# Two mixture-of-experts routers: weights standing in the array, tokens streaming, logits turned back per batch

## The chip, the cores and the metric

The kernel runs on one core of a Trainium2 chip. The metric is the device time of one execution in microseconds (us), and lower is better. TensorE (PE in the profile; its weight loads are PEld), VectorE (DVE), ScalarE (ACT), GpSimd (POOL) and SyncE (SP) each work through a program of their own in order and meet at semaphores.

## The reference

Two transformer layers run one behind the other on x of 4 batches x 512 tokens x 512 columns, all in fp32. Each layer has an adaptive layer norm, an attention, a second norm, and a mixture of 8 experts of which every token takes 2. What matters here is how a token finds its experts:

```
layer 0:  logits = xt @ gate_w                       # (2048, 512) @ (512, 8)
          probs  = softmax(logits);  top_p, top_i = top_k(probs, 2)
layer 1:  logits = einsum('bsh,he->bse', x, Wr)      # (4, 512, 512) with (512, 8)
          probs  = softmax(logits);  topk_w, topk_idx = top_k(probs, 2);  topk_w /= sum(topk_w)
```

Here xt and x are the outputs of each layer's second norm. The chosen experts get the tokens, their results are weighted and added, and in layer 0 a shared expert runs over all tokens as well.

## The kernel before

A batch is 512 tokens, that is TB = 4 tiles of P = 128 tokens; the 512 columns are KC = 4 chunks of 128. `RouterPass` (L956 on) makes the logits of one batch in each call, and each layer has one: four batches, so eight passes in all. One pass goes over the four tiles. TensorE turns a tile's four chunks with transposes against the identity into one half of `t_psum` (L992). ScalarE copies the half into `h_t` (L1005). TensorE multiplies: for each chunk the turned tile (128 columns by 128 tokens) is the stationary operand and the router's weight chunk (128 x 8) is streamed (L983), so the tile's logits lie with the tokens on the partitions, 128 x 8, in `l_psum`. TensorE turns tile i+1 before it multiplies tile i, and two halves of `t_psum` and of `h_t` alternate. At the end of a batch ScalarE copies the 128 x 32 logits of the four tiles into `logits` (L1007) and raises `logits_taken`. In fp32 each matmul of L983 appears in the trace as two weight loads and two matmuls, so a tile has 8 pairs.

The passes stand at written-out places in each engine's program; there is no planner.

- Layer 0, batches 0 and 1, before the experts (`project_and_experts0`, L1488 on): TensorE projects the attention's output tile by tile (`project`, L1476), runs the pass of batch 0 behind ten of these tiles, projects two more, turns the first two chunks of the shared expert's input (`turn`, L1378), projects the last four, turns the other two chunks, and runs the pass of batch 1. `turn(..., c=0)` waits until the pass of batch 0 has had its tiles taken (L1364), because `turn` writes the PSUM banks that the router's `t_psum` uses; chunk 0 goes into `hb[:, 2]` and chunk 1 into `hb[:, 1]`. ScalarE runs `router.scalar(act, 0)`, then the root and centering of the norm of batch 1, the copies of the turned input, `router.scalar(act, 1)`, then root (L904) and centering (L918) of batch 2.
- Layer 0, batches 2 and 3, inside the shared expert (the first call of `body`): TensorE alternates `hidden(a)` (L1385 to L1387: 12 matmuls for 512 tokens) and `output(a)` (L1424 to L1426: 12 more), and has the pass of batch 2 behind `output(1)`, that of batch 3 behind `output(6)` (L1441, L1443). For every chunk of weights ScalarE copies the high part of w2 (L1541) and POOL subtracts it from the whole (L1324); `output` waits for that. ScalarE's copy of the next w2 chunk stands behind its part of the pass. The branch of an expert (`hidden(0, None)`) has a stationary operand of 32 columns.
- Layer 1, one pass for each batch (`attention1_and_routing`, `body`, L2172 on): TensorE turns the probabilities of batch b (L2177), multiplies the context (L2182), turns and scores batch b+1 (L2146, L2166), and runs the pass of batch b. ScalarE's order behind `router.scalar(act, b)` is the first products of the combination of batch b+2 where there is one (L1870), then the copies of the turned probabilities of batch b+1 (L2218). VectorE's sums (L1878) need these products, and its subtraction of the largest logit (L1946) needs `logits_taken`.

The weights of the attention's modulation (L159) are multiplied with a stationary operand of 4 columns and 512 columns streamed.

Of the kernel before, what the change touches and what calls it, by code (L numbers as in the profile page):

```python
# [14 lines left out]
P = 128  # L15
# [3 lines left out]
TB = S // P  # L19
# [3 lines left out]
E = 8  # L23
# [35 lines left out]
class Core:  # L59


    def __init__(self, nc, stack, ins, out):
        self.nc, self.stack, self.ins, self.out, self.sems = nc, stack, ins, out, {}
        self.x = None
        self.ident = self.sb("ident", [P, P])
        self.passed = self.sem("waits_passed")
        self.eps = self.sb("eps", [P, 1])

        self.early_mean, self.early_rstd = (self.sb(f"early_{n}", [P, EARLY * TB]) for n in ("mean", "rstd"))
        self.mod_rows = nc.dram_tensor("mod_rows", (2, 6, B, D), F32, kind="Internal").ap()  # L70
        self.h_rows0 = nc.dram_tensor("h_rows0", (T, D), F32, kind="Internal").ap()
        self.shared_out = nc.dram_tensor("shared_out", (T, D), F32, kind="Internal").ap()
        self.dispatch = nc.dram_tensor("dispatch0", (E * REGION, D), F32, kind="Internal").ap()
        self.expert_out = nc.dram_tensor("expert_out0", (E * REGION, D), F32, kind="Internal").ap()


        self.dispatch1 = nc.dram_tensor("dispatch1", (E * T + SPARE * P, D), F32, kind="Internal").ap()
        self.qk_parts = nc.dram_tensor("qk_parts", (QUADS, B, 4, P, S), F32, kind="Internal").ap()
        self.v_rows = nc.dram_tensor("v_rows", (B, P, TB, D), F32, kind="Internal").ap()
# [26 lines left out]
class Modulation:  # L106
# [19 lines left out]
    def place(self, buf, row):  # L126
        first, g = self.spot[row]
        return buf[first:first + B, g % self.BANKS, :]
# [827 lines left out]
class RouterPass:  # L956


    def __init__(self, k, st, name, w_name, norm, logits, before=0, banks=None, place=None):

        self.k, self.norm, self.logits, self.w_name, self.before = k, norm, logits, w_name, before
        self.w_loaded = k.sem(f"{name}_w_loaded")
        place = place or (lambda n, *shape: k.sb(f"{name}_{n}", [P, *shape], stack=st))
        self.w = place("w", KC, E)
        self.h_t = place("h_t", 2, KC, P)
        self.t_psum, self.l_psum = banks or (k.ps(f"{name}_t_psum", [P, 2, KC, P], st),
                                             k.ps(f"{name}_l_psum", [P, TB, E], st))
        self.t_full, self.t_taken, self.tile_routed, self.logits_taken = (
            k.sem("router_t_full"), k.sem("router_t_taken"), k.sem("router_tile_routed"), k.sem("router_logits_taken"))

# [6 lines left out]
    def tensor(self, pe, b):  # L977
        pe.wait_ge(self.w_loaded, 16)

        def logits_of(i):  # L980
            pe.wait_ge(self.t_taken, self.count(b, i + 1))
            for c in range(KC):
                mm = pe.matmul(self.l_psum[:, i, :], self.h_t[:, i % 2, c, :], self.w[:, c, :],  # L983
                               start=(c == 0), stop=(c == KC - 1))
            mm.then_inc(self.tile_routed, 1)

        for i in range(TB):
            pe.wait_ge(self.norm.h_ready, self.norm.count(b, i + 1))

            pe.wait_ge(self.t_taken, self.count(b, max(i - 1, 0)))  # L990
            for c in range(KC):
                mm = pe.transpose(self.t_psum[:, i % 2, c, :], self.norm.h_tile(b, i)[:, c * P:(c + 1) * P], self.k.ident[:, :])  # L992
            mm.then_inc(self.t_full, 1)
            if i == 0:
                pe.wait_ge(self.logits_taken, self.before + b)
            else:
                logits_of(i - 1)
        logits_of(TB - 1)

    def scalar(self, act, b):  # L1000
        for i in range(TB):
            act.wait_ge(self.t_full, self.count(b, i + 1))

            act.wait_ge(self.tile_routed, self.count(b, max(i - 1, 0)))
            act.copy(self.h_t[:, i % 2, :, :], self.t_psum[:, i % 2, :, :]).then_inc(self.t_taken, 1)  # L1005
        act.wait_ge(self.tile_routed, self.count(b, TB))
        act.copy(self.logits[:, bass.ds(b * TB, TB), :], self.l_psum[:, :, :]).then_inc(self.logits_taken, 1)  # L1007

    def wait_h_free(self, dve, b):

# [43 lines left out]
def project_and_experts0(k, ctx_t, wproj, logits, routing):  # L1054
# [38 lines left out]
    with ExitStack() as st:  # L1093
        def sb(n, shape, dtype=F32):
# [24 lines left out]
        y = k.ps("e0_y", [P, 5, D], st)  # L1119
# [2 lines left out]

        router = RouterPass(k, st, "r0", "gate_w", norm, logits, banks=(
            hb[:, 1:3, :].rearrange("p a (c n) -> p a c n", c=KC),
            y[:, 4, 0:TB * E].rearrange("p (t e) -> p t e", t=TB)))
        cp = y[:, 4, :].rearrange("p (a n) -> p a n", a=2)
        early_shared = [norm.h[:, :, :], x_raw[:, 0:TB, :], norm.h[:, :, :]]
        early_rows = [late_rows, spare_rows]
# [10 lines left out]
        place = total  # L1139
# [13 lines left out]
        def splits(v):  # L1153

            return 4 * v if isinstance(v, int) and v < FIRST else 5 * v - FIRST
# [45 lines left out]
        with nc.Block() as block:  # L1201
# [154 lines left out]
            def _(pe):  # L1356
                def turn(v, tiles, c, first=False):


                    before = splits(v)  # L1360
                    if c == 0:
                        pe.wait_ge(x_loaded, 16 * v + 16)
                        if first:
                            pe.wait_ge(router.t_taken, TB)  # L1364
                    elif c in (None, 1):

                        if not first:
                            pe.wait_ge(gelu_done, 2 * STEPS * v)
                    else:

                        pe.wait_ge(xt_split, before + c - 1)
                    if c is None:
                        for n in range(KC):
                            mm = pe.transpose(hb[:, 0, n * P:(n + 1) * P], x_raw[:, 4, n * P:(n + 1) * P], k.ident[:, :])
                        mm.then_inc(xt5_full, 1)
                    else:
                        for t in range(4):
                            mm = pe.transpose(hb[:, 2 - c % 2, t * P:(t + 1) * P],  # L1378
                                              x_raw[:, t, c * P:(c + 1) * P], k.ident[:, :])
                        mm.then_inc(xt_full, 1)  # L1380

                def body(v, w, tiles, after):
# [72 lines left out]
                    def last_steps(used):  # L1455
                        hidden(STEPS - 1, 0, used)
                        if isinstance(v, int) and v == 0:
                            count()
                        if not after:
                            output(STEPS - 2, 1, used)  # L1460
                            output(STEPS - 1, 0, used, last=True)
                            return
                        turn(v + 1, after[1], 0)
                        output(STEPS - 2, 1, used, {1: [1], 3: [None] if after[1] == 5 else []})
                        output(STEPS - 1, 0, used, {0: [2], 2: [3]}, last=True)
# [27 lines left out]
                for c in (0, 1):  # L1493
                    turn(0, 4, c, first=True)
# [1128 lines left out]
def program(nc, ins, out):  # L2623
    with ExitStack() as stack:
        k = Core(nc, stack, ins, out)
        routing = Routing(k, "route", stack)
        tile_expert = k.sb("tile_expert", [P, 3, TILES1], I32)
        logits = k.sb("logits", [P, NT, E])

        k.x = k.sb("x_resid", [P, NT, D])  # L2630
        with ExitStack() as ctx_stack:

            ctx_t = k.sb("ctx_t", [P, QUADS, B, S], stack=ctx_stack)
            wproj = k.sb("wproj_sb", [P, KC, D], stack=ctx_stack)
            with ExitStack() as first_stack:
                first_stacks = k.sb("a0_first_stacks", [P, 2, 4, S], F32R, stack=first_stack)
                project_qkv(k, ctx_t, wproj, first_stacks)
                k.retire("q_", "mod_", "ln1_")
                attention0(k, ctx_t, wproj, first_stacks)
            k.retire("a0_", "x_", "zero_")  # L2640
            project_and_experts0(k, ctx_t, wproj, logits, routing)
        k.retire("p_", "rt0_", "r0_", "e0_")
        with ExitStack() as weight_stack:
            weights = Experts1Weights(k, weight_stack)
            weights.place_gate_up(weight_stack)
            attention1_and_routing(k, routing, logits, weights, tile_expert)
            experts1(k, weights, tile_expert)
        combine_to_output(k, routing)
# [59 lines left out]
```

## Time and profile before

| | us |
|---|---|
| median of 3 runs | 2517.76 |
| lowest and highest run | 2516.69, 2523.09 |
| the profiled execution, its own time | 2531.68 |
| its span, first to last instruction | 2530.0 |
| TensorE matmul busy in it | 2272.0 |
| VectorE, ScalarE, GpSimd busy in it | 1182.8, 742.0, 676.7 |

The profile is of one execution. Busy time counts compute instructions alone; a matmul's end is modelled, and matmuls overlap the weight loads and one another, so a busy TensorE need not be working at its peak. PEclk is the share of full speed that TensorE's clock was granted: 1.00 is 2.4 GHz, 0.50 is 1.2 GHz. In a row of the timeline, square brackets hold the idle time before the group and, behind the arrow, what ended it.

### The profile page before, as it was taken

Reading aid. Unit: us, or ns where it says so; the run is one execution under the profiler, and the core shown is the slowest. Engines: PE = TensorE matmul, PEld = TensorE weight load, DVE = VectorE, ACT = ScalarE, POOL = GpSimd, SP = SyncE. Lnnn points to the kernel's source line nnn. Section 1 sums busy time; section 2 is a strip of 40 time slices with the busy share of each in tenths; the row PEclk is TensorE's granted clock in tenths of the full one; section 3 lists DMA queues with packets and bytes.
Section 4 is the critical chain, followed back from the end, with each engine's and each line's share of the span. In section 5 each row is a group of like instructions: output and inputs, shape, how many; then the busy total and the mean of one; then the engine's idle time right before and its main releaser. Section 6 shows DMA issues by size and latency. Waiting matters only on the chain. (4 is left out here: it accounts for less than half of the span.)

```text
span 2530.0 us, 30699 instructions
## 1 busy us (share of the span) xinstructions
PE 2272.0 (90%) x10175; PEld 1640.1 (65%) x10176; DVE 1182.8 (47%) x1942; ACT 742.0 (29%) x1287; POOL 676.7 (27%) x572
## 2 busy tenths in 40 slices
PE   6997999898999999999999999999968875999970
PEld 4664444356877788888788898878745543566640
DVE  3343888566565443435544333444755852111114
ACT  4223666423322222222322222222223221121211
POOL 1002666543124411112222111212630412000016
PEclk8998999998999999999999999999988886999995
DMA  6546766232235533333344333334634315212225
GB/s 258 200 157 169 216 189 160 87 109 73 116 142 180 186 144 151 109 155 143 144 160 142 152 120 124 133 141 160 230 88 148 108 46 220 94 66 66 65 76 179
DMA packets 115839, 354.60 MB, mean 140 GB/s; under 512 B 9680, under 2 KB 10064, under 8 KB 99280
## 3 DMA queue, kind: packets, MB, share of 16 engines
q1 hardware_dynamic: 92320, 284.64, 32.9%
q0 software_dynamic: 16080, 54.28, 5.9%
q10 hardware_dynamic: 7360, 14.68, 1.5%
q8 instruction: 43, 0.70, 0.1%
q14 instruction: 36, 0.29, 0.0%
HBM read 236.43 MB, written 117.00 MB: 140 GB/s over the span
## 5 line engine op out<-in xcount | busy, mean ns | idle before, releaser
L1324 POOL TENSOR_TENSOR e_w_lo<-e_w_raw,e_w_hi 128x512 fp32r<-128x512 f32 x192 | 262.8, 1369 | 945.9 <-ACT e_w_hi L1541 944.4
L1385 PE MATMUL e_h<-e_x_hi,e_w_hi 128*128 128x512 f32 (+1 forms) x1024 | 366.3, 358 | 28.6 <-DVE e_w_lo L1652 16.5
L1387 PE MATMUL e_h<-e_x_hi,e_w_lo 128*128 128x512 f32 (+1 forms) x1024 | 363.4, 355 | 0.0
L1386 PE MATMUL e_h<-e_x_lo,e_w_hi 128*128 128x512 f32 (+1 forms) x1024 | 363.4, 355 | 0.0
L1662 DVE CAST e_g_hi<-e_g_raw 128x640 fp32r<-128x640 f32 (+1 forms) x192 | 98.6, 513 | 551.7 <-ACT e_g_raw L1533 551.2
L1424 PE MATMUL e_y<-e_w_hi,e_g_hi 128*128 128x512 f32 x832 | 330.3, 397 | 2.7 <-POOL e_w_lo L1324 2.5
L1425 PE MATMUL e_y<-e_w_lo,e_g_hi 128*128 128x512 f32 x832 | 324.8, 390 | 0.0
L1426 PE MATMUL e_y<-e_w_hi,e_g_lo 128*128 128x512 f32 x832 | 324.3, 390 | 0.0
L1533 ACT ACTIVATE e_g_raw<-e_h,e_b_sb 128x512 f32<-128x512 f32 (+1 forms) x256 | 155.9, 609 | 461.4 <-PE e_h L1387 450.2
L1385 PEld LDWEIGHTS e_h<-e_x_hi,e_w_hi 128*128 128x128 f32 x1024 | 196.3, 192 | 61.1 <-issue 14.6
L1541 ACT ACTIVATE e_w_hi<-e_w_raw 128x512 fp32r<-128x512 f32 x192 | 121.3, 632 | 371.9 <-PE e_y L1426 365.1
L1386 PEld LDWEIGHTS e_h<-e_x_lo,e_w_hi 128*128 128x128 f32 x1024 | 196.2, 192 | 22.6
L1387 PEld LDWEIGHTS e_h<-e_x_hi,e_w_lo 128*128 128x128 f32 x1024 | 195.9, 191 | 21.4
L2459 PE MATMUL e_gu_psum<-e_wgu,e_xt 128*128 x624 | 199.2, 462 | 0.9 <-ACT e_xt L2509 0.9
L634 POOL TENSOR_TENSOR a_prob_sums<-a_prob 128x512 f32<-128x512 f32 x128 | 160.4, 1282 | 94.2 <-ACT a_prob L771 94.2
L1424 PEld LDWEIGHTS e_y<-e_w_hi,e_g_hi 128*128 128x128 f32 x832 | 156.6, 188 | 34.8 <-issue 4.7
L1426 PEld LDWEIGHTS e_y<-e_w_hi,e_g_lo 128*128 128x128 f32 x832 | 156.3, 188 | 33.7
L1425 PEld LDWEIGHTS e_y<-e_w_lo,e_g_hi 128*128 128x128 f32 x832 | 156.7, 188 | 28.4
L771 ACT ACTIVATE a_prob<-a_scores_t 128x512 f32<-128x512 f32 x256 | 142.4, 598 | 86.7 <-PE a_scores_t L669 81.6
L796 DVE TENSOR_REDUCE a_max<-a_scores 128x2 f32<-128x1024 f32 x120 | 141.4, 1216 | 55.6 <-PE a_scores L654 55.1
L2459 PEld LDWEIGHTS e_gu_psum<-e_wgu,e_xt 128*128 128x128 f32 x624 | 116.1, 191 | 69.9 <-issue 20.6
L1664 DVE TENSOR_TENSOR e_g_lo<-e_g_raw,e_g_hi 128x640 fp32r<-128x640 f32 (+1 forms) x192 | 156.0, 813 | 6.6
(308 smaller groups left out, 3096.9 us busy)
## 6 DMA issues: line engine op xcount, KB each, us to landing
e_w_raw<-in_w SPq DMA_DIRECT2D x96, 1024.0 KB, 6.9
dispatch<-e_bproj SPq DMA_DIRECT2D x8, 4096.0 KB, 18.0
qk_parts<-a_parts SPq DMA_DIRECT2D x16, 1024.0 KB, 4.3
ctx_t<-in_wmod SPq DMA_DIRECT2D x12, 1024.0 KB, 8.2
e_wgu<-in_wgu SPq DMA_DIRECT2D x8, 1408.0 KB, 17.2
a_stacks<-qk_parts SPq DMA_DIRECT2D x20, 512.0 KB, 7.6
dispatch<-zero_rows POOLq DMA_DIRECT2D x10, 1024.0 KB, 11.3
ctx_t<-dispatch SPq DMA_DIRECT2D x8, 1280.0 KB, 7.9
```

What stands on the lines that cost most here:

```text
L634: pool.tensor_tensor(sums[:, p, a, :], prob[:, 2 * p, a, :], prob[:, 2 * p + 1, a, :], ALU.add).then_inc(summed, 1)
L771: act.activation(prob[:, t, a, :], scT[:, n % 2, :], ACT.Exp, scale=NORM).then_inc(p_ready, 1)
L1324: pool.tensor_tensor(w2l[:, c % 2, :], w2_raw[:, c // GROUP % 2, c % GROUP, :], w2h[:, c % 2, :].bitcast(F32), ALU.subtract).then_inc(w2_s ...
L1385: pe.matmul(out, wh[:, c, :], xh[:, c, rows], start=(c == 0), stop=False)
L1386: pe.matmul(out, wh[:, c, :], xl[:, c, rows], start=False, stop=False)
L1387: mm = pe.matmul(out, wl[:, c, :], xh[:, c, rows], start=False, stop=(c == KC - 1))
L1424: pe.matmul(y[:, t, :], sh, wh, start=False, stop=False)
L1425: pe.matmul(y[:, t, :], sh, wl, start=False, stop=False)
L1426: mm = pe.matmul(y[:, t, :], sl, wh, start=False, stop=last)
L1533: act.activation(dst[:, rows], hb[0:width, i, 0:n], ACT.Gelu, bias=bias).then_inc(gelu_done, 2 // len(parts))
L1664: dve.tensor_tensor(lo, raw, hi.bitcast(F32), ALU.subtract).then_inc(g_split, 1)
L2459: mm = pe.matmul(pgu[:, 2 * p + which, 0:INNER], xt[:, p, c, :], w, start=(c == 0), stop=(c == KC - 1))
```

## The change

The logits' matmul has its operands exchanged: the router's weight chunk (128 x 8) is loaded as the stationary operand and the 128 tokens of the turned tile are streamed. The logits of a tile so come out with the 8 experts on the partitions, 8 x 128, and the four tiles of a batch fill one PSUM bank as 8 x 512. Behind the last tile ScalarE copies the 8 x 512 into a new buffer `l_t`, TensorE waits for that copy and turns it back with four transposes of 8 x 128 into the first half of `t_psum`, and ScalarE copies the 128 x 32 from there into `logits` as before. Since the turned logits lie in `t_psum`, the wait for the earlier batch's `logits_taken` moves ahead of the first transposes of a pass, and in layer 0 the second chunk of the first `turn` now waits for the logits of batch 0.

```diff
@@ RouterPass.__init__
-                                             k.ps(f"{name}_l_psum", [P, TB, E], st))
+                                             k.ps(f"{name}_l_psum", [P, TB * P], st))
+        self.l_t = place("l_t", TB * P)
+        self.turned = self.t_psum[:, 0, 0, 0:TB * E].rearrange("p (t e) -> p t e", t=TB)
+        self.l_copied, self.l_turned = k.sem("router_l_copied"), k.sem("router_l_turned")
@@ RouterPass.tensor
-                mm = pe.matmul(self.l_psum[:, i, :], self.h_t[:, i % 2, c, :], self.w[:, c, :],
+                mm = pe.matmul(self.l_psum[0:E, i * P:(i + 1) * P], self.w[:, c, :], self.h_t[:, i % 2, c, :],
                                start=(c == 0), stop=(c == KC - 1))
...
             pe.wait_ge(self.t_taken, self.count(b, max(i - 1, 0)))
+            if i == 0:
+                pe.wait_ge(self.logits_taken, self.before + b)
             for c in range(KC):
                 mm = pe.transpose(self.t_psum[:, i % 2, c, :], ...
             mm.then_inc(self.t_full, 1)
-            if i == 0:
-                pe.wait_ge(self.logits_taken, self.before + b)
-            else:
+            if i > 0:
                 logits_of(i - 1)
         logits_of(TB - 1)
+        pe.wait_ge(self.l_copied, self.before + b + 1)
+        for i in range(TB):
+            mm = pe.transpose(self.turned[:, i, :], self.l_t[0:E, i * P:(i + 1) * P], self.k.ident[0:E, 0:E])
+        mm.then_inc(self.l_turned, 1)
@@ RouterPass.scalar
         act.wait_ge(self.tile_routed, self.count(b, TB))
-        act.copy(self.logits[:, bass.ds(b * TB, TB), :], self.l_psum[:, :, :]).then_inc(self.logits_taken, 1)
+        act.copy(self.l_t[0:E, :], self.l_psum[0:E, :]).then_inc(self.l_copied, 1)
+        act.wait_ge(self.l_turned, self.before + b + 1)
+        act.copy(self.logits[:, bass.ds(b * TB, TB), :], self.turned).then_inc(self.logits_taken, 1)
@@ project_and_experts0: the banks of layer 0's router; turn
-            y[:, 4, 0:TB * E].rearrange("p (t e) -> p t e", t=TB)))
+            y[:, 4, :]))
...
-                        if not first:
+                        if first:
+                            pe.wait_ge(router.logits_taken, 1)
+                        else:
                             pe.wait_ge(gelu_done, 2 * STEPS * v)
```

## Rows read from the trace of the kernel before

**Rows 1.** The head of the page.

```profile
span 2530.0 us, 30699 instructions
```

**Rows 2.** Timeline of layer 0's first pass: start us, us, engine, line, operation.

```profile
519.48 7.89 PE L1476 MATMUL e_y<-wproj_sb,ctx_t 128*128 128x512 f32 x18
...
528.48 1.06 PE L983 MATMUL e_y<-r_w,r_h_t 128*128 128x8 f32 x8 [0.24 <-ACT r_h_t L1005]
...
531.04 1.91 PEld L983 LDWEIGHTS e_y<-r_w,r_h_t 128*128 128x128 f32 x16
...
533.09 0.18 ACT L1007 COPY logits<-e_y 128x32 f32<-128x32 f32 x1 [1.15 <-PE e_y L983]
```

**Rows 3.** Timeline, router pass of layer 1's batch 1, and VectorE behind it.

```profile
1999.03 1.88 PE L983 MATMUL r_l_psum<-e_wgu,a_r_h_t 128*128 128x8 f32 x8 [4.64 <-ACT a_r_h_t L1005]
...
2007.56 0.18 ACT L1007 COPY logits<-r_l_psum 128x32 f32<-128x32 f32 x1 [2.63 <-PE r_l_psum L983]
...
2008.47 2.74 DVE L1878 SCALAR_TENSOR_TENSOR e_wgu<-e_wgu,route_weight 128x512 f32<-128x512 f32 x4 [7.95 <-ACT e_wgu L1870]
```

**Rows 4.** Stretches: length, busy PE, PEld, DVE, ACT, POOL, then PEclk, DMA share, GB/s.

```profile
533.00:536.40 3.40, 3.40 (x6) 1.34 (x6) 3.22 (x11) 0.48 (x2) 0.00 (x0) 0.51 0.91 161
...
574.00:576.00 2.00, 0.23 (x1) 0.27 (x2) 0.35 (x1) 1.99 (x3) 2.00 (x3) 1.00 0.00 0
...
1914.00:1916.00 2.00, 1.23 (x6) 0.86 (x5) 0.00 (x0) 1.17 (x2) 0.00 (x0) 0.64 1.05 246
```

**Rows 5.** Streams behind which the clock is higher: one line's instructions, two timeline rows.

```profile
L159 PE MATMUL mod_psum<-ctx_t,c_t_silu x16: 593/1057/1057, 12.1 to 17.8; 128*4 128x512 f32 x16
...
568.25 0.61 PE L1385 MATMUL e_h<-e_x_hi,e_wd_hi 128*32 128x512 f32 x1
...
1911.65 3.38 PE L2177 MATMUL a_psum<-ident,a_prob 128*128 128x128 f32 x16 [3.80 <-DVE a_prob L2250]
```

**Rows 6.** Small operations: two timeline rows and one line's instructions.

```profile
19.93 0.79 PEld L448 LDWEIGHTS mod_cols_psum<-ident,mod_rows_sb 4*128 4x128 f32 x8 [2.64 <-issue]
...
575.03 0.59 ACT L1533 ACTIVATE e_branch_g_raw<-e_h 32x512 f32<-32x512 f32 x1
...
L1385 PE MATMUL e_h<-e_x_hi,e_wd_hi x8: 309/309/328, 888.9 to 892.0; 128*32 128x320 f32 x8
```

**Rows 7.** Timeline, the router passes of layer 0's batches 1, 2 and 3.

```profile
560.10 1.68 PE L983 MATMUL e_y<-r_w,r_h_t 128*128 128x8 f32 x8 [0.24 <-ACT r_h_t L1005]
...
568.52 0.30 ACT L904 ACTIVATE n_sd<-n_mean_var,eps 128x4 f32<-128x4 f32 x1
...
594.58 1.06 PE L983 MATMUL e_y<-r_w,r_h_t 128*128 128x8 f32 x8 [0.24 <-ACT r_h_t L1005]
...
599.93 0.77 PE L1385 MATMUL e_h<-e_x_hi,e_w_hi 128*128 128x512 f32 x1
...
602.51 1.28 POOL L1324 TENSOR_TENSOR e_w_lo<-e_w_raw,e_w_hi 128x512 fp32r<-128x512 f32 x1 [18.73 <-ACT e_w_hi L1541]
...
604.99 0.40 PE L1424 MATMUL e_y<-e_w_hi,e_g_hi 128*128 128x512 f32 x1
...
631.65 1.06 PE L983 MATMUL e_y<-r_w,r_h_t 128*128 128x8 f32 x8 [0.24 <-ACT r_h_t L1005]
...
641.92 0.56 PE L1424 MATMUL e_y<-e_w_hi,e_g_hi 128*128 128x512 f32 x1
```

**Rows 8.** Timeline, the router passes of layer 1's batches 0, 2 and 3.

```profile
1947.51 1.06 PE L983 MATMUL r_l_psum<-e_wgu,a_r_h_t 128*128 128x8 f32 x8 [1.38 <-ACT a_r_h_t L1005]
...
1954.19 0.19 ACT L1007 COPY logits<-r_l_psum 128x32 f32<-128x32 f32 x1 [2.63 <-PE r_l_psum L983]
...
2060.25 0.19 ACT L1007 COPY logits<-r_l_psum 128x32 f32<-128x32 f32 x1 [2.63 <-PE r_l_psum L983]
...
2064.48 16.23 PE L2182 MATMUL a_psum<-a_prob_t,a_h_t 128*128 128x512 f32 x32 [0.77 <-ACT a_prob_t L2218]
...
2091.11 1.94 PE L992 MATMUL r_t_psum<-ident,e_wgu 128*128 128x128 f32 x8 [10.01 <-issue]
```

## The prediction

> **What bounds the kernel now.** The page comes first: the profiled execution spans 2530.0 us [rows 1] and took 2531.68 us by its own time, 13.9 above the median of 2517.76 of the three runs shown (2516.69 to 2523.09). My sum is made against the profiled execution, and its difference is then taken off the median. A change within 0.3% (7.5 us, so 2510.2 to 2525.3) is about what a measurement of this kernel can't tell from none.
>
> Then the timeline of the first router pass (layer 0, batch 0) [rows 2]. The reader is to see that a pass is a short relay between TensorE and ScalarE: 4.61 us go by from the first logits matmul (528.48) to the copy of the finished logits (533.09), and TensorE's queue hardly stops. The last 16 weight loads take 1.91 us, so a pair of weight load and 8-column matmul takes about 0.115 us. A pair streams 8 columns and loads 128: nearly all of its time is loading.
>
> Then the granted clock by stretches [rows 4]. Behind this pass it reads 0.51 (its level of 1.2 GHz) for 3.4 us while TensorE is busy in all of it, and it reads 0.50 during or behind each of the eight passes. The same pass in layer 1, batch 1, takes 8.53 us from 1999.03 to 2007.56 [rows 3]. What ran before the clock fell was loads of 128 columns with 8 columns streamed behind each.
>
> Last, who waits for a pass. Behind layer 1's batch 1 VectorE sat idle for 7.95 us until ScalarE's next products [rows 3], which in ScalarE's order stand right behind the logits copy. So ScalarE carries a late router into VectorE. In the experts of layer 0 the passes of batches 2 and 3 stand in TensorE's own stream, which is dense there.
>
> **The swap.** Of each tile the 4 products (8 pairs in the trace) remain, with 8 columns loaded and 128 streamed. Eighteen matmuls of 512 columns in this type take 7.89 us [rows 2], 0.43 each, so 128 columns take 0.107. The pair goes from 0.115 to 0.107: 32 pairs in a pass give 0.25 us, which I count as nothing. New are switches of the array between a 128-column and an 8-column stationary, 8 in a pass. The nearest row is the branch's 32-column matmuls between 128-column ones: the slowest, the first of a run, took 328 ns where the rest took 309 [rows 6]. At 0.02 us each this is 0.15 in a pass, 1.2 in all; the ends are 0 and 0.05 each.
>
> The Trainium skill, TensorEngine Tiling (Array Packing), section Key Properties, says that a change of the tiling mode drains TensorE. By that rule every switch would cost a drain, and the sum would come to about -2 (the third rival below, priced from rows); the row just read shows no drain of that size.
>
> **The end of a batch.** ScalarE now copies 8x512 out of PSUM, TensorE turns it in 4 transposes, ScalarE copies the 128x32 as before. The 8x512 copy lies between 0.18 (the 128x32 copy [rows 2]) and 0.59 (a 32x512 read from PSUM [rows 6]); I take 0.59, as its length is the same. Eight transposes of 4x128 load in 0.79 us [rows 6], so four take 0.4, with the last one's end 0.5, and 0.9 at 1.2 GHz. With handovers of 0.05 to 0.1 the logits come 1.3 us later at the high clock and TensorE goes on 1.4 us later, 1.7 at the low one. This is all on the path where the pass is: behind TensorE's new wait stand the projections (batch 0), the hidden matmuls of the shared expert (batches 1 to 3) and, in layer 1, the next transposes of the probabilities; ScalarE waits half a microsecond for the turn with its next root or products queued behind.
>
> **Waits that cost nothing.** The wait ahead of the second turn of layer 0 stands behind two whole projections, some 7 us of matmuls (16 times 0.43), while the logits copy comes about 1.5 us after the pass. The wait for the earlier batch's logits, moved ahead of the first transposes, is met a whole batch before. No DMA, no POOL or SP instruction is moved; SP's only wait on the logits is at the last expert.
>
> **The clock** is what decides. Three rows show by which streams it rises. Sixteen matmuls with a 4-column stationary and 512 columns streamed began at 1057 ns each, and the last took 593, from 12.1 to 17.8 [rows 5]. The branch's 32-column stationary started at 0.50 at 568.25 and the clock reads 1.00 from 574 on [rows 4, 5]. Sixteen transposes from 1911.65 ran at the low clock, 3.38 us, and the stretch from 1914 reads 0.64, so that it rose near 1915.4 [rows 4, 5]. So a narrow stationary with a long stream lifts the clock, 3.8 to 5.7 us after it begins; I take 4.7. The new pass streams 128 columns in every matmul but the last four. I expect it to hold the high clock where it begins at it, and to win it back 4.7 us into the pass where it doesn't.
>
> **The sum**, pass by pass:
> - Layer 0, batch 0: the projections ran 3.4 us at half speed behind the pass [rows 4] and now don't, 1.7 back against 1.4 paid: -0.3.
> - Batch 1: first logits at 560.10, copied at 560.10 + 4.6 + 1.3 = 566.0, so ScalarE's root starts at 566.4 where it was at 568.52 [rows 7]: -2.1. Behind it stand the centering, POOL's scaling and VectorE's shift.
> - Batch 2: logits at 594.58 + 5.9 = 600.5, 0.4 later; ScalarE's table load, its w2 copy and POOL's subtraction (602.51 + 1.28 [rows 7]) end at 604.2. TensorE resumes at 594.58 + 5.8 = 600.4 and has its hidden matmuls done at 603.0 (they took 5.06 at half speed, 599.93 to 604.99), then waits for POOL, which is late next: -0.8.
> - Batch 3: TensorE resumes at 631.65 + 5.8 = 637.4, hidden done at 640.1 against 641.92 [rows 7]: -1.8.
> - Layer 1, batch 0: 1947.51 to 1954.19 [rows 8] becomes 5.9: -0.8.
> - Batches 1 and 2: 4.7 at half speed, the other 3.7 halved, and 1.3 make 7.9 against 8.53: -0.6 each.
> - Behind batch 2 no products stand on ScalarE. From the logits copy (2060.25) to the context matmuls (2064.48) [rows 8] it waited for transposes at half speed; four copies of 0.59, as in [rows 6], and the logits copy are 2.6 of these 4.2: -1.6. The 32 context matmuls took 16.23 and at 0.43 each take 13.8: -2.4.
> - Batch 3: starts cold at 2091.11 [rows 8] and took some 10.2; 4.7 plus half of 5.5 plus 1.3 is 8.75: -1.5.
>
> Together -12.5, with the switches -11.3: 2517.8 - 11.3 = 2506.5 us. Where the shared expert runs TensorE-bound and where VectorE works without a break in layer 1, a shift at the pass is carried on and not eaten.
>
> **Rivals.**
> 1. The clock doesn't answer. An 8-column stationary uses one column in sixteen of the array; if its stream counts as little as the old one did, nothing is won back and every pass pays its end of batch: 1.4 to 1.5 in batches 0, 2 and 3 of layer 0, 1.8 in layer 1's batch 0, and 2.2 in the four passes at 1.2 GHz (1.7, with a streamed pair no cheaper there and its switches). That is +15, 2533 us. For it speaks that no row has 8 columns alone: the 4-column rows had two groups side by side. Against it speak both rows of narrow streams. It decides from the first pass on: 0.50 at the stretch behind it. Chance 0.12.
> 2. The clock is held but not won back, because the pass's transposes don't count and break up its streams. Then layer 0 gives its 5.0 and layer 1's batch 0 its 0.8; the other three passes pay 2.2 each and the 4.0 behind batch 2 are gone: with the switches of all passes +2, 2520 us, no change. The row of 16 transposes speaks against it. Chance 0.09. The Trainium skill, TensorE: Matmul & The Clock Gate, section Part 4: PE-mode transpose, says that transposes don't count as busy for the clock; by that rule it would come out this way, and the trace, where the clock rose right behind 3.38 us of nothing but transposes, disagrees.
> 3. The clock works, but half of it is lost: the switches cost 0.15 each (8 x 8 x 0.15 = 9.6, about what a matmul outlasts its successor's start), or VectorE's and POOL's waits hold batches 1 of both layers and the stretch behind batch 2. Either leaves -2 to -6, some 2514 us, no change. The 0.02 of the row is against the first; that POOL already takes 1.3 of batch 2's gain is for the second. Chance 0.14.
>
> That the swap itself does what it says is sure, but it isn't worth anything by itself: 0.115 against 0.107.
>
> **How the numbers follow.** My forecast has 0.65. Its own range is -6 to -17 (clock back after 3.8 or 5.7 us, 0.5 either way in each of three passes; 0.3 or 1.3 us for the end of a batch; the 4.0 behind batch 2 kept or lost): 2501 to 2512. Some 0.55 of its 0.65 pass 0.3%, and the third rival adds 0.04; so faster 0.59, slower 0.14 (rival 1 and part of rival 2), same 0.27. The range for 8 in 10 takes in rivals 2 and 3 and leaves out rival 1: 2500 to 2522.
>
> **What would show it.** Right: the stretch behind layer 0's batch 0 reads 1.00; a pass of layer 0's batch 3 is followed by expert matmuls at the short duration at once; the clock rises inside the passes of layer 1's batches 1, 2 and 3; the context matmuls behind batch 2 take near 13.9. Wrong: 0.5 behind the first pass, or a pass of 10 us in layer 1, or the first matmul behind each narrow run much longer than its neighbours. ScalarE's 8x512 copy much over 0.59, or more than 1.5 us between the last logits matmul and the next stage's first, would mean that the end of a batch is mis-sized.

## The result and the profile after

The changed kernel took 2515.65 us (median of 12 runs, 2512.61 to 2520.34); the kernel before, in 12 runs, 2522.56 (2505.35 to 2528.17). The ratio is 0.9971, 95% interval 0.9958 to 0.9984: faster by 0.29%, 7.3 us (4.0 to 10.6). The profiled execution took 2520.34 us. Its page's head:

```profile
span 2518.7 us, 30778 instructions
```

So the two profiled spans differ by 11.3 us [rows 1], the same as the forecast's sum, and the medians by 6.9, over a third less. That the spans fit so well is in part luck: the execution of before was 9.1 us over the median of these 12 runs and above all of them, that of after 4.7 over its own. Most of what follows is about that gap.

The pass of layer 0's batch 3 in the changed kernel (timeline: start, us, engine, line, operation; in brackets the idle time ahead of it and who ended it):

```profile
624.87 1.04 PE L999 MATMUL e_h<-ident,n_h 128*128 128x128 f32 x8
...
626.14 1.04 PE L987 MATMUL e_y<-r_h_t,r_w 128*8 128x128 f32 x8 [0.24 <-ACT r_h_t L1014]
...
628.67 0.42 PEld L999 LDWEIGHTS e_h<-ident,n_h 128*128 128x128 f32 x4 [0.22 <-issue]
...
629.26 1.62 PEld L987 LDWEIGHTS e_y<-r_h_t,r_w 128*8 128x8 f32 x16 [0.17 <-issue]
629.26 1.91 PE L987 MATMUL e_y<-r_h_t,r_w 128*8 128x128 f32 x16
...
631.21 0.57 ACT L1016 COPY r_l_t<-e_y 8x512 f32<-8x512 f32 x1 [1.26 <-PE e_y L987]
...
631.84 0.41 PE L1006 MATMUL e_h<-ident,r_l_t 8*128 8x8 f32 x4 [0.67 <-ACT r_l_t L1016]
...
632.18 0.50 PE L1398 MATMUL e_h<-e_x_hi,e_w_hi 128*128 128x512 f32 x1
632.28 0.19 ACT L1018 COPY logits<-e_h 128x32 f32<-128x32 f32 x1 [0.50 <-PE e_h L1006]
...
635.07 0.39 PE L1437 MATMUL e_y<-e_w_hi,e_g_hi 128*128 128x512 f32 x1
```

The reader is to see the new end (copy, four turns, copy, then the shared expert's hidden matmuls), a gap of 0.17 to 0.22 us in the weight loads at each change between the 128-column and the 8-column stationary, and the expert's first second-layer product (L1437) 8.93 us after the first logits matmul. In the trace of before that stretch took 10.27 us (631.65 to 641.92) [rows 7]. Two stretches of the changed kernel, behind the passes of batches 0 and 3 (length, then PE, PEld, DVE, ACT, POOL busy, the granted clock, DMA share, GB/s):

```profile
533.60:537.00 3.40, 3.40 (x10) 1.62 (x9) 1.84 (x9) 1.75 (x4) 0.00 (x0) 1.00 1.01 277
...
632.20:637.60 5.40, 5.40 (x25) 4.44 (x25) 3.69 (x6) 1.41 (x3) 1.29 (x1) 1.00 0.36 118
```

The clock reads 1.00 (2.4 GHz) where it read 0.51 before [rows 4]. In layer 1:

```profile
1993.88 1.88 PE L987 MATMUL r_l_psum<-a_r_h_t,e_wgu 128*8 128x128 f32 x8 [4.66 <-ACT a_r_h_t L1014]
...
1996.73 1.88 PE L987 MATMUL r_l_psum<-a_r_h_t,e_wgu 128*8 128x128 f32 x8
...
1999.39 1.91 PE L987 MATMUL r_l_psum<-a_r_h_t,e_wgu 128*8 128x128 f32 x16
...
2002.41 0.19 ACT L1018 COPY logits<-r_t_psum 128x32 f32<-128x32 f32 x1 [0.50 <-PE r_t_psum L1006]
...
2003.33 2.74 DVE L1891 SCALAR_TENSOR_TENSOR e_wgu<-e_wgu,route_weight 128x512 f32<-128x512 f32 x4 [7.96 <-ACT e_wgu L1883]
...
2054.42 0.19 ACT L1018 COPY logits<-r_t_psum 128x32 f32<-128x32 f32 x1 [0.50 <-PE r_t_psum L1006]
...
2057.20 13.97 PE L2195 MATMUL a_psum<-a_prob_t,a_h_t 128*128 128x512 f32 x32 [0.92 <-ACT a_prob_t L2231]
...
2081.56 1.94 PE L999 MATMUL r_t_psum<-ident,e_wgu 128*128 128x128 f32 x8 [10.00 <-issue]
...
2090.06 0.19 ACT L1018 COPY logits<-r_t_psum 128x32 f32<-128x32 f32 x1 [0.50 <-PE r_t_psum L1006]
```

Batch 1 begins at the low clock: eight matmuls take 1.88 us. Its last sixteen take 1.91, half as long each: the clock rose inside the pass. The 32 context matmuls behind batch 2 take 13.97 us (16.23 before [rows 8]), and batch 3 takes 8.50 from its first transpose to its logits copy. Before it took 10.29, from 2091.11 [rows 8] to this copy:

```profile
2101.40 0.18 ACT L1007 COPY logits<-r_l_psum 128x32 f32<-128x32 f32 x1 [2.63 <-PE r_l_psum L983]
```

**Where the time of these two traces came from.** Distances between events that both have, in us, worked out from such rows (for before [rows 2, 3, 7, 8]; W is the first second-layer product behind a pass):

```
layer 0                              before   after   change
first logits, batch 0 to batch 1      31.62   31.55    -0.07
batch 1 to batch 2                    34.48   31.48    -3.00
batch 2 to batch 3                    37.07   35.54    -1.53
batch 3 to W                          10.27    8.93    -1.34
layer 1
first logits, batch 0 to batch 1      51.52   50.55    -0.97
batch 1 to batch 3's transposes       92.08   87.68    -4.40
batch 3's transposes to logits copy   10.29    8.50    -1.79
```

Together -13.1; the span shows -11.3, so 1.8 was given back outside these stretches; where is not shown.

### The profile page after: what moved, and what is told of

Its sections match the earlier page's. It is cut to its first block and busy times, and to the rows that moved or that the text cites. A ratio compares the mean times of both kernels' runs of the same rounds, so it can differ in the third digit from the quotient of the medians.

```text
span 2518.7 us, 30778 instructions
## 1 busy us (share of the span) xinstructions
PE 2245.8 (89%) x10207; PEld 1605.9 (64%) x10208; DVE 1184.6 (47%) x1942; ACT 746.9 (30%) x1295; POOL 678.2 (27%) x572
## 5 line engine op out<-in xcount | busy, mean ns | idle before, releaser
L1437 PE MATMUL e_y<-e_w_hi,e_g_hi 128*128 128x512 f32 x832 | 329.8, 396 | 2.7 <-POOL e_w_lo L1335 2.5
L1437 PEld LDWEIGHTS e_y<-e_w_hi,e_g_hi 128*128 128x128 f32 x832 | 156.3, 188 | 34.5 <-issue 4.7
```

What stands on the lines that cost most here:

```text
L1437: pe.matmul(y[:, t, :], sh, wh, start=False, stop=False)
```

## The experiments

Each ratio is against the kernel before, timed in the same session on the same chip (there 2521.4 us, 2512.36 to 2532.14 in 29 runs, for the first four; 2521.4 in 18 for the next; 2523.01 in 16 for the last two).

**1. The kernel before, unchanged (no edit).**

> The kernel before, unchanged. Question: the two profiled executions differ by 11.4 us, and the passes alone by some 13, while the medians differ by 6.9. Theory: where TensorE's low stretches fall, and how long they last, differs from execution to execution of one and the same kernel, and the profiled execution of before had more of them than the median. Then the runs spread over 15 us or more, and their times fall as their mean granted clock rises, by some 8 us for 0.01 of clock (11.4 us for 0.939 to 0.952 in the two traces); this profile again shows 0.5 in or behind each of the eight passes. Rival: the spread is DMA or the first stage of layer 0, and does not go with the clock; then the gain in the passes is the same in every execution and the rest of the profile has to differ.

Measured: 2521.33 us (2511.52 to 2528.06), ratio 1.0002 (0.9984 to 1.0019), profiled span 2515.7, clock 0.943. The spread of 16.5 us is as expected. The two runs of the lowest clock (0.938) took 2527 and 2528, the two of the highest (0.943) 2517 each: with the clock on the whole (the fastest, 2511.52, had 0.942), but some 20 us for 0.01, more than twice what I expected. The part on the eight passes fell, and that is the finding. Stretches of this execution, the first behind batch 0, the next two from the first logits matmul to W in layer 0's batches 2 and 3, the last layer 1's batch 1:

```profile
533.00:536.40 3.40, 3.40 (x6) 1.70 (x7) 3.25 (x10) 0.48 (x2) 0.00 (x0) 0.53 0.90 131
...
591.90:599.20 7.30, 7.27 (x53) 6.79 (x54) 0.78 (x4) 3.92 (x7) 0.28 (x1) 1.00 0.00 0
625.80:633.10 7.30, 7.25 (x53) 6.76 (x54) 0.49 (x1) 2.47 (x5) 1.29 (x1) 1.00 0.78 325
1985.10:1993.60 8.50, 8.50 (x41) 8.50 (x42) 1.45 (x4) 1.58 (x4) 5.03 (x5) 0.50 0.52 200
```

Batches 2 and 3 of layer 0 ran at 1.00 throughout, with the old 8-column stream. And at 1.00 the old pass is the shorter one (timeline of batch 3):

```profile
624.57 1.03 PE L992 MATMUL e_h<-ident,n_h 128*128 128x128 f32 x8
...
625.85 1.06 PE L983 MATMUL e_y<-r_w,r_h_t 128*128 128x8 f32 x8 [0.24 <-ACT r_h_t L1005]
...
628.51 1.90 PE L983 MATMUL e_y<-r_w,r_h_t 128*128 128x8 f32 x16
...
630.26 0.48 PE L1385 MATMUL e_h<-e_x_hi,e_w_hi 128*128 128x512 f32 x1
...
633.10 0.39 PE L1424 MATMUL e_y<-e_w_hi,e_g_hi 128*128 128x512 f32 x1
```

First logits matmul to W: 7.25 us, against 8.93 with the swap and 10.27 in the first profile of before.

**2. The changed kernel, unchanged (no edit).**

> The changed kernel, unchanged, beside the others of this call. Theory: its spread is under 10 us, because its passes no longer lose the clock, whatever the execution; ratio to the kernel before 0.997 (0.995 to 0.999). Layer 0's four passes show 1.00 throughout. Rival: its low stretches in the passes come back in this profile, so that their absence in the first was chance.

Measured: 2515.73 us (2508.55 to 2519.02), ratio 0.9971 (0.9955 to 0.9988), profiled span 2511.3, clock 0.952. The spread is 10.5 us against 16.5, a little over the expected 10. Batches 2 and 3 took 8.88 and 8.93 to W, to a hundredth what they took in the first profile. "1.00 throughout" missed once: inside batch 1 the clock fell, as this stretch shows, and the way from batch 1 to batch 2 took 32.23 instead of 31.48.

```profile
559.10:562.50 3.40, 3.40 (x17) 1.96 (x15) 3.26 (x6) 0.86 (x2) 0.00 (x0) 0.50 0.00 0
```

So the swapped pass loses the clock less often, not never.

**3. The clock without the swap.** The tokens stand as before; the eight weight columns are streamed sixteen times over.

```
-    k.ps(f"{name}_l_psum", [P, TB, E], st)
+    k.ps(f"{name}_l_psum", [P, TB, P], st)
-    mm = pe.matmul(self.l_psum[:, i, :], self.h_t[:, i % 2, c, :], self.w[:, c, :],
+    mm = pe.matmul(self.l_psum[:, i, :].rearrange("p (a e) -> p a e", e=E), self.h_t[:, i % 2, c, :],
+                   self.w[:, c:c + 1, :].broadcast_to([P, P // E, E]),
-    act.copy(self.logits[:, bass.ds(b * TB, TB), :], self.l_psum[:, :, :]).then_inc(self.logits_taken, 1)
+    act.copy(self.logits[:, bass.ds(b * TB, TB), :], self.l_psum[:, :, 0:E]).then_inc(self.logits_taken, 1)
```

The second turn of layer 0 also waits for the first logits, as in the changed kernel, since the whole bank is now written.

> The clock without the swap: the orientation of before (a tile of tokens stands, the weights stream), but the 8 weight columns are streamed sixteen times over, 128 columns a matmul, into 128 columns of PSUM of which the copy takes 8; no turn at a batch's end. Theory (it is the columns streamed that hold the clock, and which operand stands does not matter): the passes run at the high clock as in the changed kernel, a pair takes about 0.13 us, as in the transposes, and the logits come 1.2 us earlier than in the changed kernel in each pass; 7 to 11 us under the changed kernel, so 2505 to 2509, ratio to before 0.993 to 0.996. Rival (the orientation itself holds the clock): 0.5 behind the passes as before, the time of before or up to 5 us more, 2520 to 2528.

Measured: 2501.55 us (2500.16 to 2507.35, 6 runs), ratio 0.9931 (0.9908 to 0.9954). The rival falls; the gain over the changed kernel is 14 us, more than the 7 to 11 expected. The same pass, and the stretch behind batch 0:

```profile
619.21 1.03 PE L993 MATMUL e_h<-ident,n_h 128*128 128x128 f32 x8
...
620.49 1.16 PE L983 MATMUL e_y<-r_w,r_h_t 128*128 128x128 f32 x8 [0.24 <-ACT r_h_t L1006]
...
623.14 1.91 PEld L983 LDWEIGHTS e_y<-r_w,r_h_t 128*128 128x128 f32 x16
623.25 2.00 PE L983 MATMUL e_y<-r_w,r_h_t 128*128 128x128 f32 x16
...
625.00 0.48 PE L1388 MATMUL e_h<-e_x_hi,e_w_hi 128*128 128x512 f32 x1
...
627.83 0.39 PE L1427 MATMUL e_y<-e_w_hi,e_g_hi 128*128 128x512 f32 x1
```

```profile
528.70:532.10 3.40, 3.40 (x10) 1.50 (x9) 3.22 (x11) 0.48 (x2) 0.00 (x0) 1.00 0.88 145
```

128 streamed columns cost 0.10 us a pass over 8 (5.79 against 5.69 from the first transpose to the next stage, 7.34 against 7.25 to W): the last sixteen loads take 1.91 us here as in the old pass [rows 2], and sixteen matmuls 2.00 against 1.90. The clock behind batch 0 reads 1.00 where it read 0.51 and 0.53. It was not held everywhere: in batch 1 of layer 0 it fell to 0.50 in this form too, as is shown under "All sights".

**4. The end of a batch twice.** In the changed kernel the copy to `l_t`, the four turns and the copy to the logits are done twice, each with its waits (ScalarE's side; TensorE's four turns stand in the same loop).

```
+        for again in range(2):
             act.copy(self.l_t[0:E, :], self.l_psum[0:E, :]).then_inc(self.l_copied, 1)
-            act.wait_ge(self.l_turned, self.before + b + 1)
+            act.wait_ge(self.l_turned, 2 * (self.before + b) + again + 1)
-            act.copy(self.logits[:, bass.ds(b * TB, TB), :], self.turned).then_inc(self.logits_taken, 1)
+            mm = act.copy(self.logits[:, bass.ds(b * TB, TB), :], self.turned)
+        mm.then_inc(self.logits_taken, 1)
```

> The changed kernel with the end of a batch done twice: the 8x512 copy, the four turns and the 128x32 copy are repeated in each of the eight passes. Theory: an end costs 1.3 us on the path in each pass: 8 to 11 us over the changed kernel, 2524 to 2527, ratio to before 1.000 to 1.002. Rival (the end hides behind other work, as VectorE or POOL are late anyway): 0 to 4 us over the changed kernel, 2516 to 2520.

Measured: 2526.48 us (2519.78 to 2537.41), ratio 1.0028 (1.0011 to 1.0045): 10.8 us over the changed kernel's median, as the theory said. The ratio lies over the expected 1.000 to 1.002, and by the two ratios (1.0028 and 0.9971) the second end costs some 14 us. Batch 3 of layer 0 shows the second end:

```profile
636.74 0.57 ACT L1018 COPY r_l_t<-e_y 8x512 f32<-8x512 f32 x1 [1.26 <-PE e_y L987]
637.37 0.41 PE L1007 MATMUL e_h<-ident,r_l_t 8*128 8x8 f32 x4 [0.67 <-ACT r_l_t L1018]
637.81 0.18 ACT L1020 COPY logits<-e_h 128x32 f32<-128x32 f32 x1 [0.50 <-PE e_h L1007]
637.89 0.57 ACT L1018 COPY r_l_t<-e_y 8x512 f32<-8x512 f32 x1
638.52 0.41 PE L1007 MATMUL e_h<-ident,r_l_t 8*128 8x8 f32 x4 [0.74 <-ACT r_l_t L1018]
638.96 0.18 ACT L1020 COPY logits<-e_h 128x32 f32<-128x32 f32 x1 [0.50 <-PE e_h L1007]
...
641.75 0.39 PE L1440 MATMUL e_y<-e_w_hi,e_g_hi 128*128 128x512 f32 x1
```

1.15 us a repeat (636.74 to 637.89), eight times 9.2, and the kernel became longer by that or more. It isn't hidden.

**5 and 6. The swap in one layer alone.** A flag of the router chooses the form by layer (`before == 0` for layer 0 alone, `before > 0` for layer 1 alone); the old form ends ahead of the turn. For layer 1 alone, the second turn of layer 0 has no wait on the logits either, as in the kernel before.

```
+        self.swapped = before == 0
...
+                if self.swapped:
+                    mm = pe.matmul(self.l_psum[0:E, i * P:(i + 1) * P], self.w[:, c, :], self.h_t[:, i % 2, c, :],
+                else:
+                    mm = pe.matmul(self.plain[:, i, :], self.h_t[:, i % 2, c, :], self.w[:, c, :],
...
+        if not self.swapped:
+            return
```

> The swap in layer 0's router alone; layer 1's stands as before. Theory (in layer 0 the old passes lose the clock in some executions and keep it in others, so the swap there wins about 6 us in the one and loses some 4 in the other, as in the two profiles of before): no change on the median, -3 to +2 us, ratio to before 0.999 to 1.001. Rival (as forecast, the clock falls behind every old pass): -5 us, ratio 0.998.

> The swap in layer 1's router alone; layer 0's stands as before. Theory: nearly the whole gain of the changed kernel is here, since batches 1 to 3 of layer 1 begin at the low clock in every execution: -5 to -8 us, ratio to before 0.997 to 0.998, and the spread of the runs stays as wide as that of before (over 12 us), as layer 0's passes still draw their clock by lot. Rival (half of it in each layer): -3 to -4 us, ratio 0.9985. The profile's layer 0 is a third sight of the old passes.

Measured: layer 0 alone 2519.28 us (2514.76 to 2526.58), ratio 0.9989 (0.9977 to 1.0002), -2.8 us (-5.8 to +0.5). Layer 1 alone 2513.07 us (2502.69 to 2517.68, 7 runs), ratio 0.9961 (0.9944 to 0.9979), -9.8 us (-14.1 to -5.3), with a spread of 15 us as expected. Layer 0's figure lies in the theory's range, but its interval does not exclude the rival's -5. Layer 1's lies outside the theory's -5 to -8 (2521.4 less 2513.07, the medians' own difference, is 8.3), though its interval takes in most of that. That most of the gain is layer 1's holds; the sum of both (-12.6) is more than both at once gave (-7.3), within what these intervals leave open.

**7 and 8. The kernel before, two more looks (no edit).**

> The kernel before once more, for the clock of layer 0's four passes alone. Theory: batches 0 and 1 show 0.5 behind or in the pass as in both profiles so far; batches 2 and 3, which showed 0.5 in one profile and 1.00 in the other, show either. Rival: one of the two profiles was an exception, and all further ones look like the other.

> The same as the run ahead of it, a fourth sight: either picture in batches 2 and 3 of layer 0, and 0.5 in batches 1 to 3 of layer 1 in all of them.

Measured: the third took 2521.86 us, the fourth 2518.73. The third, from first logits matmul to W in batches 2 and 3:

```profile
589.40:599.80 10.40, 10.39 (x52) 9.48 (x53) 2.50 (x5) 3.90 (x7) 1.29 (x1) 0.67 0.00 0
626.50:636.90 10.40, 10.38 (x52) 9.36 (x53) 1.64 (x2) 2.45 (x5) 1.28 (x1) 0.67 0.74 291
```

It lost the clock as the first profile did; the fourth kept it (7.25 in both batches). Neither picture was an exception. In batches 0 and 1 of layer 0 all four fell in the pass or behind it, and in layer 1 all four were at 0.50 by the end of every pass.

**9. The control of the wide stream.** Its layout, strided copy and wait, with 8 columns streamed.

```
-    mm = pe.matmul(self.l_psum[:, i, :].rearrange("p (a e) -> p a e", e=E), self.h_t[:, i % 2, c, :],
-                   self.w[:, c:c + 1, :].broadcast_to([P, P // E, E]),
+    mm = pe.matmul(self.l_psum[:, i, 0:E], self.h_t[:, i % 2, c, :], self.w[:, c, :],
```

> The control of the wide stream: its PSUM layout, its strided copy and its extra wait, but 8 weight columns streamed as before. Theory (what won in the wide stream is the columns streamed, by the clock): the time of before, 2519 to 2524, ratio 0.998 to 1.002, the spread of before (over 10 us), and 0.5 in batches 0 and 1 of layer 0 and in all of layer 1's. Rival (the layout or the wait moved the time): 2501 to 2512.

Measured: 2522.10 us (2514.22 to 2531.51), ratio 1.0003 (0.9985 to 1.0021). Layout and wait move nothing. (Its batches 2 and 3 of layer 0 kept the clock, 7.25 us to W in each; batches 0 and 1 and all of layer 1 did not.)

**10. The wide stream again (no edit against experiment 3).**

> The wide stream again, beside its control on one chip. Theory: 2500 to 2505, ratio to before 0.992 to 0.994, 15 to 20 us under its control; a pass of layer 0's batch 3 takes 5.8 us from its first transpose to the next stage's first matmul, 0.1 more than an old pass at the high clock and 1.5 less than the swapped one. Rival (the first time was a run of luck, 6 runs): 2508 or more, near the changed kernel.

Measured: 2505.85 us (2499.79 to 2509.42, 6 runs), ratio 0.9940 (0.9917 to 0.9963), 16 us under its control. The median is just past the expected 2505; the pass took 5.78 us from 620.62 to 626.40. Only the columns streamed differ between this and its control, and at the high clock they make a pass 0.10 us longer. So the 15 to 17 us of the two ratios (0.9940 and 0.9931) are time that the old pass lost to the clock. It is the version that beats both kernels: no swap and no turn.

**All sights side by side.** Six executions show the old form in each layer and three the swapped one (experiments 5 and 6 give one layer of each). Us from batch 0's first logits matmul to W behind batch 3 (layer 0) or to batch 3's logits copy (layer 1), from rows like those above:

```
layer 0, old form   113.44 (first)  104.51 (1)  113.11 (7)  104.45 (8)  104.47 (9)  104.52 (6)   mean 107.4
layer 0, swapped    107.50 (first)  108.25 (2)  107.48 (5)                                       mean 107.7
layer 0, wide       103.75 (3)      101.92 (10)
layer 1, old form   153.89 (first)  152.33 (1)  152.69 (7)  152.71 (8)  152.71 (9)  152.69 (5)   mean 152.8
layer 1, swapped    146.73 (first)  146.14 (2)  146.12 (6)                                       mean 146.3
layer 1, wide       140.78 (3)      144.15 (10)
```

In layer 0 the old form comes in two kinds, some 8.8 us apart: twice batches 2 and 3 lost the clock, four times neither did. The swapped form lies between. The means give +0.3 us for layer 0 and -6.5 for layer 1, -6.2 in all, inside the measured 4.0 to 10.6. Six executions fix layer 0's share only roughly: with 104.5 where the clock is kept, 113.3 where it is lost and 107.7 for the swap, experiment 5's -2.8 would want it lost in about two of three, and two of six lies at the edge of that interval.

Batch 1 of layer 0 shows a loss of another kind. In the first trace of before the clock fell behind two or three of the logits matmuls (0.67 from 560 to 561, 1.68 us for the first eight [rows 7] and not 1.06), and in experiments 2 and 3 it fell within the first eight as well, with 128 columns streamed. The first line below is the transposes ahead of it in the first trace, the second its stretch, the third experiment 3's:

```profile
558.77 1.09 PE L992 MATMUL e_h<-ident,n_h 128*128 128x128 f32 x8 [1.57 <-DVE e_x_lo L1635]
...
560.00:561.00 1.00, 0.90 (x6) 0.90 (x6) 1.00 (x2) 0.54 (x2) 0.00 (x0) 0.67 0.00 0
...
555.00:558.60 3.60, 3.60 (x21) 3.60 (x20) 3.31 (x9) 0.65 (x2) 0.00 (x0) 0.53 0.00 0
```

Ahead of this pass TensorE stood idle for 1.57 us (1.42 in the wide form), also in the executions that kept the clock here. So the narrow stream is not the only thing behind which the clock fell; whether the idle time had a part in it no run shows.

## Why the prediction was wrong

The mechanism (the stream decides the clock, and the clock pays for the end of a batch) was right in the main; the size for the kernel as it usually runs was not. That the sum met the pair of traces was in part luck: its terms missed by up to 0.9 us either way (batch 1 to batch 2 gave 3.00 where I had 2.1), and of the 13.1 us that the stretches gave, 1.8 were lost elsewhere.

**The step that failed** is in two sentences. The first: the clock "reads 0.50 during or behind each of the eight passes". That held in the execution I had; for batches 2 and 3 of layer 0 it holds in two of six, and the early fall in batch 1 in one of six. The second: the sum is made against the profiled execution "and its difference is then taken off the median". That execution was 13.9 us over the median I named, and I never asked what made it slow. Part of it was the very loss that the change removes: the stretch of layer 0 above was 6.0 us over its mean, that of layer 1 1.1; the rest is not placed. A difference made against an execution that had lost its clock in all eight passes was taken off a median of runs of which, by the six executions, most keep it in batches 2 and 3 of layer 0. My terms for batches 1, 2 and 3 of layer 0 (-2.1, -0.8, -1.8) should each have stood with a chance; against experiment 1's execution the swap gains 0.25 from batch 1 to batch 2 (31.73 to 31.48, where the pair gave 3.00), and costs 1.62 from batch 2 to batch 3 (33.92 to 35.54) and 1.68 from batch 3 to W. Layer 0 was forecast at -5.0 before switches and came out at +0.3 on the mean; layer 1 at -7.5 and came out at -6.5. Nor does the reading that loads of 128 columns with 8 columns streamed behind each ran before the clock fell fit batch 1 of the first trace, where two or three such pairs had run.

**The swap by itself** "isn't worth anything": right in sign, and the term for the switches was mis-sized. Sixteen loads fell from 1.91 to 1.62 us, but the gaps at the changes of stationary ate that up: from the first logits matmul to the start of the last sixteen, 3.12 us against 2.66 at the same clock (experiment 1). That is 0.46 a pass where I had 0.15, and 3.7 us in eight passes where I had 1.2. Four of a pass's changes lie in that stretch, so each costs 0.12 net of the shorter loads, near the 0.15 of my third rival; but only these four show it, not eight. The Trainium skill, TensorEngine Tiling (Array Packing), section Key Properties, says that a change of the tiling mode drains TensorE. The gaps of 0.17 to 0.22 us in the loads at each change agree in kind; whether they are that drain no run shows.

**The end of a batch** was sized a little high: the 8x512 copy took 0.57 (0.59 forecast), and TensorE came to the next stage 2.92 us after the start of the last sixteen instead of 1.75, 1.17 more where I had 1.4. With the switches a swapped pass costs 1.63 us more than an old one at the high clock, forecast 1.55: two misses, +0.31 and -0.23, that nearly cancel.

**The clock** is held where the pass starts high and is won back where it starts low: right in the rows (1.00 behind batch 0 of layer 0, doubled speed inside layer 1's batch 1), but not always, as batch 1 of layer 0 shows in experiment 2. Experiments 3, 9 and 10 show that the streamed columns do it, and not which operand stands. So the first rival (the clock doesn't answer) and the second (held but not won back) both fall.

**Layer 1, one by one.** In this pair of traces batch 1 gained nothing: 8.53 us from first logits matmul to logits copy before and after, where I had 7.9, and VectorE's wait stayed at 7.96. This too differs between executions of the swapped form: in experiments 2 and 6 batch 1 ran at the high clock from its first logits on and took 6.14, while batch 2 took 8.83 where it took 7.72 here. Behind batch 2 the copy-to-context time fell from 4.23 to 2.78 (-1.45, forecast -1.6) and the context matmuls to 13.97 (13.8 forecast). Batch 3 took 8.50 (8.75 forecast).

The third rival's time (2514 us) was the nearest to the result, but for another reason in the main than its two: the changes of stationary cost 3.7 us and not 9.6 (with which its sum would be -2.9, where it says about -2), and most of the gap was layer 0's old passes keeping the clock.

## What to carry to other kernels

When a forecast rests on a state that the chip chooses (here the granted clock), count in how many executions a stage shows it before its price enters the sum; a profiled execution well above the median is a warning that it may hold more of the loss than usual, as it did here. To hold TensorE's clock through a stage of narrow products, streaming the few columns several times over was worth 15 to 17 us here for 0.10 us a pass, while turning the product round cost 1.6 us a pass for much the same clock. Price a reorientation by the work needed to turn its result back, at the high clock.

## What was not expected of the hardware

- The same instructions ran at 0.67 or at 1.00 from one execution of one kernel to the next (10.40 or 7.25 us for the same stretch), and batches 2 and 3 of layer 0 went together in all six sights. What decides it was not found. The Trainium skill, TensorE: Matmul & The Clock Gate, Part 1: The HAM clock gate, says that what sets the clock runs free of the kernel's start, so that the number of slow matmuls differs from run to run. The six sights agree that it differs; whether for that reason no run shows.
- TensorE lost half its clock while it was busy almost without a break: 10.39 of 10.40 us in layer 0's batch 2 of experiment 7, at 0.67 on average. And it stayed at 0.50 through layer 1's batch 1 in experiment 1, busy in 8.50 of 8.50 us with both matmuls and loads.
- A moving operand that reads the same eight columns sixteen times over ran about as fast as one of 128 different columns: eight matmuls in 1.06 to 1.16 us (experiment 3), eight of the swapped form in 1.04.
